# Four cross attentions of a fused transformer kernel: who adds masks and biases, and where the first unit starts

## Chip, cores and metric

One Trainium2 chip, all 8 of its cores, one launch. Each core works on its own 256 positions (queries) of one of the two batch entries; the cores exchange nothing. The metric is the device time in microseconds of the slowest core.

## Reference

Eight blocks stand one behind another, each `x = x + block(layernorm(x))`: four cross attentions over a context of 77 rows, each followed by a feed-forward network. `x` is (2, 1024, 256), the context (2, 77, 256).

```
x = x + L0_xattn(LN(x), ctx)          # 8 heads, no mask            (name xa, stage a)
x = x + L0_ffn(LN(x))                 # self attention + 2 experts  (stage s)
x = x + L1_xattn(LN(x), ctx, mask)    # 16 heads, mask per query    (xb, stage b)
x = x + L1_ffn(LN(x))                 # 8 experts, top 4            (f1)
x = x + L2_xattn(LN(x), ctx)          # 16 heads, relative bias     (xc, stage c)
x = x + L2_ffn(LN(x))                 # 8 experts, top 2            (f2)
x = x + L3_xattn(LN(x), ctx, mask)    # 16 heads, mask per key      (xd, stage d)
x = x + L3_ffn(LN(x))                 # fixed-point network         (f3)

# in one cross attention
scores = q @ k.T / sqrt(d)
L1: scores = where(mask == 0, -1e9, scores)
L2: scores = scores + bias[head, query, key]      # no division by sqrt(d)
L3: scores = where(mask == 0, -inf, scores)
out = softmax(scores) @ v @ wo + bo
```

## The kernel before

Everything is kept feature-major: `x`, `n` (the normed `x`) and `t` (the attention's output) are 128 partitions by 2 feature blocks by 256 positions (`TB`). The program is a row of regions: `a` (computed for all 1024 positions, width `TA`), `s`, `b`, `c` and `d` (width `TB`). In a region each part (a layer norm, a cross attention, the experts) puts its instructions into the streams of the engines in the order in which the parts are listed; an engine works through its stream strictly in that order and waits at semaphores.

Stages b, c and d begin alike: `layer_norm` (n6, n8, n10), in stage b then `biases_by_offset` (one matmul at L721, a copy by ScalarE at L727 for which TensorE waits, and a trip through DRAM that builds stage c's bias table), and then `cross_attention` (xb, xc, xd).

In `layer_norm` at width `TB`, TensorE computes means with a matrix of 1/256 (L250), then runs a function passed as `meanwhile` (here the keys of the context, L514, banks 4 and 5), then the variances (L264), then four matmuls that only keep it busy (`hold_clock`, L172, into bank 3; an fp32 matmul shows as two records, so four of them are x8 in a row). VectorE subtracts the mean (L308), ScalarE squares (L328) and computes the inverse root by Ln and Exp (L334, L339), VectorE multiplies (L315), and `n` is there.

In `cross_attention`, TensorE computes the values of the context (L521, and for a bias on them L523, bank 6), then the queries (L538, banks 0 and 1 at width `TB`), then two holding matmuls, and then waits for all that unit 0 to 3 will need: both query blocks copied by ScalarE (L618), both blocks of `k_diag` made by VectorE (L665), the values copied by ScalarE (L612), and in xd the mask. ScalarE's order is keys (L605), values (L612), queries (L618).

The attention itself runs over 4 units in stages b to d (two tiles of 128 queries times two groups of 8 heads). For a unit the scores are 2 matmuls of 128x308 (4 heads by 77 keys each) into two banks. The mask or bias depends on the attention: xb takes a minimum with a table `cap` on VectorE (L680, `adjust == "replace"`); xc adds its bias and xd its mask (`low`) on TensorE, with one more matmul with the identity for each matmul of scores (L558, L555). VectorE takes the maximum (L683) and subtracts it (L685), ScalarE takes the exponential (L632), TensorE transposes 8 heads into banks 4 and 5 (L566), and the two banks are copied to SBUF: in xb by ScalarE in one instruction of 77x1024 (L626, `low_heads == 8`), in xc and xd one by ScalarE and one by VectorE (L626, L695). TensorE then multiplies by ones and by the values (L582), ScalarE computes the reciprocal of the sums as Exp(-Ln) (L639, L641), and VectorE multiplies into `t` (L700). Step n of the loop holds the scores of unit n, the transposes of unit n-2 and the values of unit n-3; after the scores of unit 1 TensorE runs four holding matmuls (bank 7). Banks 0/1 and 2/3 take turns for the scores, so unit n waits until unit n-2 has been subtracted. When all units are done, the output projection begins (L236).

xa, in region a, has 8 heads and 8 times the units of 128 queries; it has no mask.

Of the kernel before, what the change touches and what calls it, by code (L numbers as in the profile page):

```python
# [22 lines left out]
P = 128  # L23
B, S, D = 2, 1024, 256
PARTS = CORES // B
TA = S
# [148 lines left out]
def layer_norm(r, m, name, src, dst, width, src_ready, gain=None, shift=None, linear_of=None, plus=None, plus_ready=always, plus_gain=None,  # L175
               meanwhile=None, then=None, prepared=False, again=None):
# [49 lines left out]
    def tensor(pe):  # L226
        if linear_of:
            operand, operand_ready, weight, _ = linear_of
            w = weight.get(pe) if isinstance(weight, Part) else m.weight(pe, *weight)
            for c in chunks:  # L230
                operand_ready(pe, (c + 1) * CW)
                if c >= 2:
                    pe.wait_ge(ready, per * (c - 1))
                for j in range(KD):
                    for k in range(KD):
                        mm = pe.matmul(m.ps[:, 4 + KD * (c % 2) + j, 0:CW], w[:, k, j * P:(j + 1) * P], operand[:, k, at(c)],  # L236
                                       start=k == 0, stop=k == KD - 1)
                mm.then_inc(projected, 1)
            if width == TB:
                hold_clock(pe, m, 3, 3)  # L240

        for c in chunks:
            if width == TA:
                there(pe, c)
                for k in range(KD):
                    mm = pe.matmul(m.ps[:, c, 0:CW], m.mean_w[:, :], src[:, k, at(c)], start=k == 0, stop=k == KD - 1)
                mm.then_inc(mean, 1)
            else:
                pe.wait_ge(halved, c + 1)
                pe.matmul(m.ps[:, c, 0:CW], m.mean_w[:, :], sq[:, c, 0, :], start=True, stop=True).then_inc(mean, 1)  # L250
        if meanwhile:
            meanwhile(pe)
        elif width == TB:
            hold_clock(pe, m, 3, 3)

        for c in chunks:
            if width == TA:
                pe.wait_ge(squared, c + 1)
                for k in range(KD):
                    mm = pe.matmul(m.ps[:, c, 0:CW], m.mean_w[:, :], sq[:, c, k, :], start=k == 0, stop=k == KD - 1)  # L260
                mm.then_inc(var, 1)
            else:
                pe.wait_ge(folded, c + 1)
                pe.matmul(m.ps[:, c, 0:CW], m.mean_w[:, :], sq[:, c, 0, :], start=True, stop=True).then_inc(var, 1)  # L264
        if width == TB:
            hold_clock(pe, m, 4, 3)
# [177 lines left out]
def cross_attention(r, m, name, src, src_ready, dst, width, heads, adjust, scale, bq, bk, bv, small, biases=None, context_first=False):  # L444
# [20 lines left out]
    low_heads = 8 if adjust == "replace" else 4  # L465
# [6 lines left out]
    if adjust == "replace":  # L472
        replaced, = r.semaphores(name, ["replaced"])
# [19 lines left out]
    if adjust == "replace":  # L493
        mask_i = small["mask_q"]
        cap = sb("cap", [P, NTL, S2])
    if adjust == "keep":
        mask_i, mask_c = small["mask_b"], small["mask_bT"]
        keep = sb("keep", [P, S2])
        low = sb("low", [P, 4, S2])
        keep_c = sb("keep_c", [S2, 1])  # L500
    if adjust == "bias":
        bias_t = biases.table

# [22 lines left out]
    def tensor(pe):  # L526
        if not context_first:
            keys_of_context(pe)
        values_of_context(pe)
        wq = m.weight(pe, name[1], "wq")  # L530

        for c in range(NCW):
            src_ready(pe, (c + 1) * CW)
            for j in range(KD):
                if c >= 2:
                    pe.wait_ge(q_evac, KD * (c - 2) + j + 1)
                for k in range(KD):
                    mm = pe.matmul(m.ps[:, KD * (c % 2) + j, 0:CW], wq[:, k, j * P:(j + 1) * P], src[:, k, c * CW:(c + 1) * CW],  # L538
                                   start=k == 0, stop=k == KD - 1)
                mm.then_inc(q_full, 1)  # L540
        if width == TB:
            hold_clock(pe, m, 2, 7)

        def scores_of(n):
            i, part = n // nr, n % nr
            if n >= 2:
                pe.wait_ge(s_sub, n - 1)
            for j in range(nj):
                fb, h = (hv * part + 4 * j) // hb, (hv * part + 4 * j) % hb
                to = m.ps[:, 2 * (n % 2) + j, 0:4 * S2]  # L550
                added = adjust in ("keep", "bias")
                mm = pe.matmul(to, qT[:, fb, i * P:(i + 1) * P], k_diag[:, fb, h:h + 4, :].rearrange("p h s -> p (h s)"),  # L552
                               start=True, stop=not added)
                if adjust == "keep":
                    mm = pe.matmul(to, m.ident[:, :], low[:, :, :].rearrange("p h s -> p (h s)"), start=False, stop=True)  # L555
                if adjust == "bias":
                    head = hv * part + 4 * j
                    mm = pe.matmul(to, m.ident[:, :], bias_t[:, i, head:head + 4, :].rearrange("p h s -> p (h s)"), start=False, stop=True)  # L558
# [11 lines left out]
        def values(n):  # L570
            turned(pe, n)
            if n >= 2:
# [13 lines left out]
        pe.wait_ge(q_evac, NCW * KD)  # L586
        pe.wait_ge(diag, KD)
        pe.wait_ge(kv_evac, KD + share)
        pe.wait_ge(val_set, 2 + share)
        if adjust == "keep":  # L590
            pe.wait_ge(adj, 3)
# [10 lines left out]
    def scalar(act):  # L602
# [12 lines left out]
        for c in range(NCW):  # L615
            for j in range(KD):
                act.wait_ge(q_full, KD * c + j + 1)
                act.activation(qT[:, j, c * CW:(c + 1) * CW], m.ps[:, KD * (c % 2) + j, 0:CW], ACT.Identity,  # L618
# [32 lines left out]
    def vector(dve):  # L651
        if adjust == "keep":
# [3 lines left out]
            dve.tensor_scalar(low[:, :, :], keep[:, :].unsqueeze(1).broadcast_to([P, 4, S2]), -1.0, BIG, ALU.add, ALU.mult).then_inc(adj, 1)  # L656
# [14 lines left out]
        def soft(n):  # L671
# [7 lines left out]
            if adjust == "replace":  # L679
                dve.tensor_tensor(s4, source, cap[:, i:i + 1, :].unsqueeze(1).broadcast_to([P, nj, 4, S2]), ALU.min).then_inc(replaced, 1)  # L680
# [26 lines left out]
    part.keys_of_context = keys_of_context  # L707
# [942 lines left out]
def build(nc, io, out):  # L1650
# [3 lines left out]
    with ExitStack() as ctx:  # L1654
# [180 lines left out]
        with region("b", TB) as r:  # L1835
            n6 = layer_norm(r, m, "n6", x, n, TB, always, meanwhile=lambda pe: xb.keys_of_context(pe))
# [8 lines left out]
        with region("c", TB) as r:  # L1845
            rh = r.buffer("rh", [P, KD, TB])
            square["r"] = r.buffer("square_r_sb", [P, 1, KD, D])[:, :, :, :]
            n8 = layer_norm(r, m, "n8", x, n, TB, always, meanwhile=lambda pe: xc.keys_of_context(pe))
# [8 lines left out]
        with region("d", TB) as r:  # L1857
            n10 = layer_norm(r, m, "n10", x, n, TB, always, meanwhile=lambda pe: xd.keys_of_context(pe))
# [110 lines left out]
```

## Time and profile before

| what | us |
|---|---|
| median of 3 runs | 642.58 |
| the 3 runs | 640.33, 642.58, 691.71 |
| the profiled execution | 637.39 |
| its slowest core (6), first to last instruction | 635.6 |
| its fastest core (4) | 625.1 |
| TensorE busy on core 6 | 593.5 (93% of the span) |
| VectorE, ScalarE busy on core 6 | 398.6 (63%), 331.8 (52%) |

The time of a run is that of the slowest core, with 1.8 us around the span of the profiled execution. Rows are of core 6 unless another is named. `PEclk` in the windows is the clock granted to TensorE as a share of 2.4 GHz; over the whole span it was 0.981 on core 6. A row of a window has, in order: from:to and length in us, busy us (and instructions) of PE, PEld, DVE, ACT and POOL, then PEclk, the busy share of the DMA engines and their GB/s. The engines are PE (TensorE matmul), PEld (its weight load), DVE (VectorE), ACT (ScalarE), POOL (GpSimd).

### The profile page before, as it was taken

Reading aid. Unit: us, or ns where it says so; the run is one execution under the profiler, and the core shown is the slowest. Engines: PE = TensorE matmul, PEld = TensorE weight load, DVE = VectorE, ACT = ScalarE, POOL = GpSimd, SP = SyncE. Lnnn points to the kernel's source line nnn. Section 1 sums busy time; section 2 is a strip of 40 time slices with the busy share of each in tenths; the row PEclk is TensorE's granted clock in tenths of the full one; section 3 lists DMA queues with packets and bytes.
Section 4 is the critical chain, followed back from the end, with each engine's and each line's share of the span. In section 5 each row is a group of like instructions: output and inputs, shape, how many; then the busy total and the mean of one; then the engine's idle time right before and its main releaser. Section 6 shows DMA issues by size and latency. Waiting matters only on the chain. (4 is left out here: it accounts for less than half of the span.)

```text
span 635.6 us, 12086 instructions; the slowest of 8 cores (625.1 to 635.6 us)
## 1 busy us (share of the span) xinstructions
PE 593.5 (93%) x4684; PEld 486.1 (76%) x4684; DVE 398.6 (63%) x836; ACT 331.8 (52%) x644; POOL 168.2 (26%) x147
## 2 busy tenths in 40 slices
PE   7999899999799999989889989999999999999975
PEld 6777689998355444439668989998788999997764
DVE  3448462767689999911465556766548677675565
ACT  4265364326326777774257556553358666632460
POOL 0200015000200000000004779960007798910020
PEclk9999899999899999999999989999999999999997
DMA  8750001200475000000980686454001975200000
GB/s 202 240 175 3 1 1 40 94 2 1 131 258 185 3 1 1 2 2 2 284 246 14 196 293 237 139 193 149 9 2 36 302 261 195 73 2 1 2 1 17
DMA packets 43822, 63.38 MB, mean 100 GB/s; under 512 B 7699, under 2 KB 36214, under 8 KB 43446
## 3 DMA queue, kind: packets, MB, share of 16 engines
q1 hardware_dynamic: 43766, 62.62, 31.1%
q8 instruction: 37, 0.61, 0.4%
q14 instruction: 19, 0.16, 0.1%
HBM read 58.87 MB, written 5.05 MB: 101 GB/s over the span
## 5 line engine op out<-in xcount | busy, mean ns | idle before, releaser
L936 POOL TENSOR_TENSOR f_w1l<-raw,f_w1h 128x512 fp32r<-128x512 f32 x56 | 70.5, 1295 | 92.9 <-ACT f_w1h L900 92.9
L1620 DVE TENSOR_REDUCE self_mp<-ps 128x1 f32<-128x512 f32 x128 | 81.1, 684 | 5.5 <-PE ps L1428 3.0
L1571 ACT ACTIVATE self_pr<-ps 128x1024 f32<-128x1024 f32 x64 | 65.3, 1024 | 26.2 <-PE ps L1518 26.2
L983 DVE CAST f_hh<-ps 128x256 fp32r<-128x256 f32 x112 | 47.2, 421 | 50.5 <-ACT ps L921 49.4
L942 POOL TENSOR_TENSOR f_w2l<-raw,f_w2h 128x512 fp32r<-128x512 f32 x56 | 72.0, 1317 | 2.9 <-ACT f_w2h L904 2.9
L818 PE MATMUL ps<-f_hh,f_w2h 128*128 128x256 f32 x224 | 64.1, 286 | 3.0 <-DVE f_hl L985 2.9
L818 PE MATMUL ps<-f_xh,f_w1h 128*128 128x256 f32 x224 | 64.9, 290 | 0.1
L921 ACT ACTIVATE ps<-ps,vec_sb 128x256 f32<-128x256 f32 x80 | 35.7, 448 | 54.2 <-PE ps L820 54.1
L819 PE MATMUL ps<-f_xl,f_w1h 128*128 128x256 f32 x224 | 63.8, 285 | 0.0
L820 PE MATMUL ps<-f_xh,f_w1l 128*128 128x256 f32 x224 | 63.8, 285 | 0.0
L820 PE MATMUL ps<-f_hh,f_w2l 128*128 128x256 f32 x224 | 63.7, 284 | 0.0
L819 PE MATMUL ps<-f_hl,f_w2h 128*128 128x256 f32 x224 | 63.6, 284 | 0.0
L985 DVE TENSOR_TENSOR f_hl<-ps,f_hh 128x256 fp32r<-128x256 f32 x112 | 47.5, 424 | 3.9
L818 PEld LDWEIGHTS ps<-f_hh,f_w2h 128*128 128x128 f32 x224 | 43.2, 193 | 3.8 <-DVE f_hl L985 3.8
L818 PEld LDWEIGHTS ps<-f_xh,f_w1h 128*128 128x128 f32 x224 | 43.4, 194 | 0.7 <-DVE f_xl L953 0.5
L819 PEld LDWEIGHTS ps<-f_xl,f_w1h 128*128 128x128 f32 x224 | 43.5, 194 | 0.1
L820 PEld LDWEIGHTS ps<-f_xh,f_w1l 128*128 128x128 f32 x224 | 43.4, 194 | 0.0
L819 PEld LDWEIGHTS ps<-f_hl,f_w2h 128*128 128x128 f32 x224 | 43.3, 193 | 0.0
L820 PEld LDWEIGHTS ps<-f_hh,f_w2l 128*128 128x128 f32 x224 | 43.2, 193 | 0.0
L1504 PE MATMUL ps<-self_pr,self_vg 128*16 128x256 f32 x512 | 39.8, 384 | 1.2 <-ACT self_pr L1571 0.6
L172 PE MATMUL ps<-ones,mean_w 128*128 128x128 f32 x262 | 38.1, 292 | 1.2 <-DVE quarters_off L1777 1.2
L1428 PE MATMUL ps<-self_kk,self_qg 32*128 32x512 f32 x128 | 39.1, 453 | 0.1
(355 smaller groups left out, 1277.9 us busy)
## 6 DMA issues: line engine op xcount, KB each, us to landing
raw<-in_f_w SPq DMA_DIRECT2D x38, 1024.0 KB, 8.9
raw<-in_fa_w SPq DMA_DIRECT2D x2, 1024.0 KB, 8.5
self_kk<-self_keys SPq DMA_DIRECT2D x1, 2048.0 KB, 11.0
bias_table<-bias_by_offset SPq DMA_DIRECT2D x2, 616.0 KB, 7.1
x_all<-in_xT SPq DMA_DIRECT2D x2, 512.0 KB, 6.0
square_a_sb<-in_square_a SPq DMA_DIRECT2D x1, 1024.0 KB, 12.9
square_slots<-in_square_s SPq DMA_DIRECT2D x1, 1024.0 KB, 18.7
self_keys<-in_keys_pad SPq DMA_DIRECT2D x1, 1024.0 KB, 15.2
```

What stands on the lines that cost most here:

```text
L172: pe.matmul(m.ps[:, bank, column:column + P], m.mean_w[:, :], m.ones[:, 0:P], start=True, stop=True)
L818: pe.matmul(out, st_h, mv_h, start=first, stop=False)
L819: pe.matmul(out, st_h, mv_l, start=False, stop=False)
L820: return pe.matmul(out, st_l, mv_h, start=False, stop=last)
L936: pool.tensor_tensor(piece1(w1l[:, s], q), piece1(raw1(e), q), piece1(w1h[:, s], q).bitcast(F32), ALU.subtract).then_inc(w1_split, 1)
L942: pool.tensor_tensor(piece2(w2l[:, s], q), piece2(raw2(e), q), piece2(w2h[:, s], q).bitcast(F32), ALU.subtract).then_inc(w2_split, 1)
L983: dve.tensor_copy(hh[:, f % RING, :], full).then_inc(h_high, 1)
L985: dve.tensor_tensor(hl[:, f % RING, :], full, hh[:, f % RING, :].bitcast(F32), ALU.subtract).then_inc(h_split, 1)
L1428: mm = pe.matmul(to, qg[of_head(j), g, i * P:(i + 1) * P], kk[of_head(j), g, half * BANK:(half + 1) * BANK], start=True, stop=True)
L1504: mm = pe.matmul(m.ps[ROWS * j:ROWS * j + COLS, 4, 0:TB], vg[:, kc, g * HG + j, :], pr[:, step // 2 % 2, kc % 2, j, :], start=kc == 0, sto ...
L1571: act.activation(pr[:, step // 2 % 2, :, heads[0]:heads[0] + 2, :].rearrange("p k h q -> p h k q"), m.ps[:, 2 * (step % 2):2 * (step % 2) ...
L1620: dve.tensor_reduce(mp[:, g % 2, i, j, half:half + 1], source, AX, ALU.max).then_inc(misc_free, 1)
```

## The change

- In n6, n8 and n10 the values of the context are computed right behind the variances (`behind`), in the place of the four holding matmuls. In stage b this puts them ahead of the bias matmul.
- At width `TB` the queries go to banks 2 and 3 (`q_bank`), the two holding matmuls behind them are gone, and the wait for everything is split: unit 0 waits for query block 0 and block 0 of `k_diag`, unit 1 for block 1 of both, and the values are waited for ahead of unit 0's values. In xa the order and the banks stay, and the wait for the values stands at unit 0's values there too.
- xc and xd no longer add bias and mask on TensorE. VectorE adds the bias table (xc) or takes the minimum with a table of one row of 77 (xd), from PSUM to SBUF, and takes maximum and difference from there, as xb did.
- In xc and xd ScalarE copies both banks of transposes in one instruction.

```diff
--- before
+++ after
-               meanwhile=None, then=None, prepared=False, again=None):
+               meanwhile=None, behind=None, then=None, prepared=False, again=None):
...
             else:
                 pe.wait_ge(folded, c + 1)
                 pe.matmul(m.ps[:, c, 0:CW], m.mean_w[:, :], sq[:, c, 0, :], start=True, stop=True).then_inc(var, 1)
-        if width == TB:
+        if behind:
+            behind(pe)
+        elif width == TB:
             hold_clock(pe, m, 4, 3)
     def halve(eng):
...
-    low_heads = 8 if adjust == "replace" else 4
+    low_heads = 8 if adjust else 4
...
-    if adjust == "replace":
+    if adjust:
...
-        cap = sb("cap", [P, NTL, S2])
+    if adjust in ("keep", "replace"):
+        cap = sb("cap", [P, NTL if adjust == "replace" else 1, S2])
...
-        low = sb("low", [P, 4, S2])
...
+    def q_bank(c, j):
+        return KD * (c % 2 if width == TA else 1) + j
...
-        values_of_context(pe)
+            values_of_context(pe)
...
                 if c >= 2:
                     pe.wait_ge(q_evac, KD * (c - 2) + j + 1)
                 for k in range(KD):
-                    mm = pe.matmul(m.ps[:, KD * (c % 2) + j, 0:CW], wq[:, k, j * P:(j + 1) * P], src[:, k, c * CW:(c + 1) * CW],
+                    mm = pe.matmul(m.ps[:, q_bank(c, j), 0:CW], wq[:, k, j * P:(j + 1) * P], src[:, k, c * CW:(c + 1) * CW],
                                    start=k == 0, stop=k == KD - 1)
                 mm.then_inc(q_full, 1)
-        if width == TB:
-            hold_clock(pe, m, 2, 7)
         def scores_of(n):
             i, part = n // nr, n % nr
+            if width == TB and n < KD:
+                pe.wait_ge(q_evac, n + 1)
+                pe.wait_ge(diag, n + 1)
             if n >= 2:
                 pe.wait_ge(s_sub, n - 1)
             for j in range(nj):
                 fb, h = (hv * part + 4 * j) // hb, (hv * part + 4 * j) % hb
                 to = m.ps[:, 2 * (n % 2) + j, 0:4 * S2]
-                added = adjust in ("keep", "bias")
                 mm = pe.matmul(to, qT[:, fb, i * P:(i + 1) * P], k_diag[:, fb, h:h + 4, :].rearrange("p h s -> p (h s)"),
-                               start=True, stop=not added)
-                if adjust == "keep":
-                    mm = pe.matmul(to, m.ident[:, :], low[:, :, :].rearrange("p h s -> p (h s)"), start=False, stop=True)
-                if adjust == "bias":
-                    head = hv * part + 4 * j
-                    mm = pe.matmul(to, m.ident[:, :], bias_t[:, i, head:head + 4, :].rearrange("p h s -> p (h s)"), start=False, stop=True)
+                               start=True, stop=True)
             mm.then_inc(s_full, 1)
         def turn(n):
...
         def values(n):
             turned(pe, n)
+            if n == 0:
+                pe.wait_ge(kv_evac, KD + share)
+                pe.wait_ge(val_set, 2 + share)
             if n >= 2:
                 pe.wait_ge(o_evac, n - 1)
...
                                            start=s == 0, stop=s == share - 1)
             mm.then_inc(o_full, 1)
-        pe.wait_ge(q_evac, NCW * KD)
-        pe.wait_ge(diag, KD)
-        pe.wait_ge(kv_evac, KD + share)
-        pe.wait_ge(val_set, 2 + share)
-        if adjust == "keep":
-            pe.wait_ge(adj, 3)
+        if width == TA:
+            pe.wait_ge(q_evac, NCW * KD)
+            pe.wait_ge(diag, KD)
         for n in range(NU + LAG + 1):
             if n < NU:
                 scores_of(n)
...
-                act.activation(qT[:, j, c * CW:(c + 1) * CW], m.ps[:, KD * (c % 2) + j, 0:CW], ACT.Identity,
+                act.activation(qT[:, j, c * CW:(c + 1) * CW], m.ps[:, q_bank(c, j), 0:CW], ACT.Identity,
...
-            dve.tensor_scalar(low[:, :, :], keep[:, :].unsqueeze(1).broadcast_to([P, 4, S2]), -1.0, BIG, ALU.add, ALU.mult).then_inc(adj, 1)
+            dve.tensor_scalar(cap[:, 0, :], keep[:, :], 2 * BIG, -BIG, ALU.mult, ALU.add).then_inc(adj, 1)
+            dve.wait_ge(adj, 3)
...
             if n >= 2:
                 dve.wait_ge(exp_done, n - 1)
             source = m.ps[:, 2 * (n % 2):2 * (n % 2) + nj, 0:4 * S2].rearrange("p j (h s) -> p j h s", s=S2)
-            if adjust == "replace":
-                dve.tensor_tensor(s4, source, cap[:, i:i + 1, :].unsqueeze(1).broadcast_to([P, nj, 4, S2]), ALU.min).then_inc(replaced, 1)
+            if adjust:
+                if adjust == "bias":
+                    dve.tensor_tensor(s4, source, by_bank(bias_t[:, i, n % nr * hv:(n % nr + 1) * hv, :]), ALU.add).then_inc(replaced, 1)
+                else:
+                    caps = cap[:, i:i + 1, :] if adjust == "replace" else cap[:, 0:1, :]
+                    dve.tensor_tensor(s4, source, caps.unsqueeze(1).broadcast_to([P, nj, 4, S2]), ALU.min).then_inc(replaced, 1)
                 dve.wait_ge(replaced, n + 1)
                 source = s4
             dve.tensor_reduce(mx4, source, AX, ALU.max).then_inc(s_max, 1)
...
-    part.keys_of_context = keys_of_context
+    part.keys_of_context, part.values_of_context = keys_of_context, values_of_context
...
-            n6 = layer_norm(r, m, "n6", x, n, TB, always, meanwhile=lambda pe: xb.keys_of_context(pe))
+            n6 = layer_norm(r, m, "n6", x, n, TB, always, meanwhile=lambda pe: xb.keys_of_context(pe),
+                            behind=lambda pe: xb.values_of_context(pe))
...
-            n8 = layer_norm(r, m, "n8", x, n, TB, always, meanwhile=lambda pe: xc.keys_of_context(pe))
+            n8 = layer_norm(r, m, "n8", x, n, TB, always, meanwhile=lambda pe: xc.keys_of_context(pe),
+                            behind=lambda pe: xc.values_of_context(pe))
...
-            n10 = layer_norm(r, m, "n10", x, n, TB, always, meanwhile=lambda pe: xd.keys_of_context(pe))
+            n10 = layer_norm(r, m, "n10", x, n, TB, always, meanwhile=lambda pe: xd.keys_of_context(pe),
+                            behind=lambda pe: xd.values_of_context(pe))
...
```

## Rows read from the trace of the kernel before

**Rows 1.** Chain that ended last, cross attention of stage d: start us, us, what

```profile
590.50 0.52 PE ps L552 x2
...
592.62 0.81 DVE xd_mx L683
```

**Rows 2.** Windows (columns as told above): loops of b and c, front of c

```profile
314.00:331.00 17.00, 14.55 (x189) 11.23 (x190) 10.18 (x15) 8.62 (x16) 0.00 (x0) 1.00 0.88 266
...
449.00:467.00 18.00, 17.47 (x206) 14.07 (x205) 9.83 (x15) 7.41 (x16) 0.00 (x0) 1.00 0.01 2
...
444.00:449.00 5.00, 4.97 (x22) 3.96 (x22) 1.85 (x4) 1.29 (x5) 0.00 (x0) 0.79 0.27 94
```

**Rows 3.** Timeline, stage b: start us, us, engine line op out<-in xcount [idle]

```profile
307.54 1.06 PE L172 MATMUL ps<-ones,mean_w 128*128 128x128 f32 x8
...
308.53 0.73 PE L721 MATMUL ps<-hot_sb,rel_sb 32*16 32x332 f32 x2
...
309.29 0.44 ACT L727 ACTIVATE by_off<-ps 16x332 f32<-16x332 f32 x1 [0.79 <-PE ps L721]
...
309.78 1.09 PE L521 MATMUL ps<-square_slots,context 128*77 128x256 f32 x4 [0.53 <-ACT by_off L727]
...
311.38 1.99 PE L538 MATMUL ps<-n,square_slots 128*128 128x256 f32 x8
...
312.55 0.47 ACT L618 ACTIVATE xb_qT<-ps,vec_sb 128x256 f32<-128x256 f32 x1 [0.56 <-PE ps L538]
...
313.21 0.61 PE L172 MATMUL ps<-ones,mean_w 128*128 128x128 f32 x4
...
313.94 2.34 PE L552 MATMUL ps<-xb_k_diag,xb_qT 128*128 128x308 f32 x8
...
330.36 2.29 PE L236 MATMUL ps<-t,square_slots 128*128 128x128 f32 x16
```

**Rows 4.** Timeline, stage c of the slowest core (6)

```profile
442.83 1.91 PE L172 MATMUL ps<-ones,mean_w 128*128 128x128 f32 x8
...
446.18 1.89 PE L538 MATMUL ps<-n,square_slots 128*128 128x256 f32 x8
...
448.54 0.79 PE L552 MATMUL ps<-xc_k_diag,xc_qT 128*128 128x308 f32 x2
...
466.23 2.28 PE L236 MATMUL ps<-t,square_slots 128*128 128x128 f32 x16
```

**Rows 5.** Timeline, front of stage c on core 0

```profile
443.53 0.76 DVE L315 TENSOR_TENSOR n<-n,rs_c 128x256 f32<-128x256 f32 x2 [1.18 <-ACT rs_c L339]
...
444.49 1.91 PE L538 MATMUL ps<-n,square_slots 128*128 128x256 f32 x8
...
446.88 0.79 PE L552 MATMUL ps<-xc_k_diag,xc_qT 128*128 128x308 f32 x2
```

**Rows 6.** Timeline, stage d

```profile
577.26 1.06 PE L172 MATMUL ps<-ones,mean_w 128*128 128x128 f32 x8
...
578.06 0.76 DVE L315 TENSOR_TENSOR n<-n,rs_d 128x256 f32<-128x256 f32 x2 [1.18 <-ACT rs_d L339]
...
579.69 1.99 PE L538 MATMUL ps<-n,square_slots 128*128 128x256 f32 x8
...
582.25 0.79 PE L552 MATMUL ps<-xd_k_diag,xd_qT 128*128 128x308 f32 x2
...
599.94 2.28 PE L236 MATMUL ps<-t,square_slots 128*128 128x128 f32 x16
```

**Rows 7.** One line's instructions: min/median/max ns, first and last start us

```profile
L680 DVE TENSOR_TENSOR xb_sc<-ps,xb_cap x4: 790/792/799, 315.3 to 322.4; 128x616 f32<-128x616 f32 x4
...
L683 DVE TENSOR_REDUCE xc_mx<-ps x4: 798/799/800, 450.9 to 458.9; 128x8 f32<-128x616 f32 x4
```

**Rows 8.** Groups by line and shape: busy us, mean ns, idle before

```profile
L626 ACT ACTIVATE xb_room_T<-ps 77x1024 f32<-77x1024 f32 x4 | 4.0, 1005 | 0.7 <-PE ps L566 0.7
...
L695 DVE COPY xc_room_T<-ps 77x512 f32<-77x512 f32 x4 | 2.7, 682 | 0.3 <-PE ps L566 0.3
```

## Prediction

> **What bounds the kernel now.** The sums over the span come first: TensorE is busy 93% of it, VectorE and ScalarE much less, so time is won where TensorE's stream gets shorter or where TensorE waits. The change touches only the three cross attentions of stages b, c and d (16 to 18 us each of 636) and the few microseconds ahead of them, so the second view is the chain that ended last. In stage d it runs through TensorE's own queue: scores, mask matmul, scores, mask matmul, and only behind unit 3's scores through VectorE [rows 1]. Its pairs of score records and of mask records, 0.52 us each, alternate. The windows say the same for stage c: 17.47 of 18.00 us busy, where the loop of stage b, whose mask is already on VectorE, has 14.55 of 17.00 [rows 2]. The third view is the timeline of the three fronts: what stands between the normed `n` and the first scores.
>
> A part that lies on this path gives its whole length back, because the experts behind b and c are bound by TensorE and start when they are reached, and behind d only the last network follows. So the sum is three fronts and two loops.
>
> **Loops of xc and xd.** From the first score matmul to the first matmul of the output projection stage c takes 466.23 - 448.54 = 17.69 us [rows 4] and stage d 599.94 - 582.25 = 17.69 [rows 6]; stage b takes 330.36 - 313.94 = 16.42 [rows 3]. After the change c and d have, unit by unit, the instruction list of b: one table operation from PSUM, maximum and difference from SBUF, one copy of 77x1024. I take b's loop as their forecast: 17.69 - 16.42 = **1.27 us each, 2.54 together**.
>
> Why not the 4.2 us that go from TensorE (16 records of bias at 0.26)? Because the limit moves. VectorE gains a pass of 0.79 us per unit and loses a copy of 0.68 [rows 7, 8]; its three passes of 0.80 give the pace of b, (322.4 - 315.3)/3 = 2.37 us, against (458.9 - 450.9)/3 = 2.67 in c now [rows 7]. Three steps at 0.30 are 0.9. Unit 0's scores are complete after 4 records and not 8, 1.04 earlier, of which the extra pass takes 0.79 back: 0.25. The last 0.12 is a tail with one copy to wait for. ScalarE's copy grows to 1.005 us; in b this holds with 0.7 us of waiting in all [rows 8], so it is inside the template.
>
> The bias add is not in the trace: its table is a full 616 elements per partition where b's is 77 broadcast over heads. Nearest is the minimum of the same output shape, also one operand from PSUM and one from SBUF, 792 ns [rows 7]. It can't be shorter than this pass of 616 elements by more than a few ns, since the maximum, with one operand, takes 799. Above, I bound it by the 1.005 us of the ScalarE copy of 1024 elements [rows 8]. At that end 4 units cost 4 x 0.21 = 0.85 us, in c alone. I take 0.79: same form, same count. Xd's table gets cheaper to build (77 for 308 columns), ahead of `k_diag` on VectorE; nobody waits for that now, so it counts as nothing. It would cost some tenths if the first scores had to wait for `k_diag`.
>
> **Fronts.** Two things change. Behind the queries, TensorE now goes through two holding matmuls and the wait for query block 1: from the first query matmul to the first scores it takes 313.94 - 311.38 = 2.56 us in b and d, 2.39 on core 0 in c [rows 3, 5, 6]. After it, scores of unit 0 need only block 0. That block's copy begins 1.17 us behind the first query matmul and takes 0.47 [rows 3], so it is there at 1.64, ahead of the queue: the eight query records issue in 313.21 - 311.38 = 1.83 us [rows 3]. So 1.83 decides: 0.73 in b, 0.73 in d, 0.56 in c. Unit 1's wait, for block 1 and the second `k_diag`, falls behind unit 0's scores (four records, 1.0 us) and is over by then.
>
> Ahead of the queries, the values take the place of holding matmuls; how much that gives depends on when `n` is ready.
> - d: values take 1.6 us (311.38 - 309.78 in b, with the bias row) [rows 3]. Started at 577.26 they end at 578.86; `n` is complete at 578.06 + 0.76 = 578.82 [rows 6]. Queries at 578.95 for 579.69: **0.74**.
> - c: without a bias row `n` is complete on core 0 at 444.29 and queries already begin at 444.49 [rows 5]: **0 to 0.1**, because cover was all the holding matmuls were. On core 6 TensorE was at its lower level here, the granted clock 0.79 between 444 and 449 [rows 2], the eight holding records took 1.91 us instead of 1.06 [rows 3, 4], and the queries began only at 446.18, far behind `n`. Removing work from a slow stretch is worth more: I put 0.7 to 0.8 more on such a core.
> - b: now bias matmul at 308.53, copy from 309.29 for 0.44, values 309.78, queries 311.38. After: values 307.54 to 309.14, bias matmul, copy 0.76 later, queries at 309.14 + 1.25 = 310.39: **0.99**. ScalarE's key copy (and `k_diag` behind it) shifts by 0.6 us, to be complete near 310.9 and 312.4; unit 0 needs the first half, at 311.6, and starts at 312.2.
>
> Fronts together: b 1.72, c 0.6, d 1.47, so 3.8 us; 4.5 with core 6's slow stretch.
>
> **What costs nothing.** The moved wait for values falls to unit 0's values, three steps later. In xa nothing but that wait moves, and the query copies waited for there end behind the values' copy. Nothing is put into SP's or POOL's queue, taken from it or moved past it. The DMA engines are idle in c's loop (share 0.01) and at 0.88 in b's [rows 2]; what runs there last is the bias table, which nobody reads before c, so the earlier start of b's experts meets no load. The two added waits of VectorE, for its own table and its own minimum, hold back only VectorE's next pass and are inside b's pace.
>
> **Sum.** 2.54 + 3.8 = 6.3, with 0.7 for the slow stretch of core 6 7.0; I take 6.4. Against the profiled execution: 637.39 - 6.4 = 631.0. The other runs shown lie higher, 640.33 and 642.58 (the median). The middle of 637.39, 640.33 and 642.58 is 640.33, so I forecast 640.33 - 6.4 = **634 us**; against the median this is -1.3%. A difference under 2% can't be told from no change by a measurement like this.
>
> **A rule that speaks against it.** With the identity and holding matmuls gone, TensorE gets gaps between its bursts in c and d. Stage b's loop has them, 14.55 us busy in 17.00, at granted clock 1.00 [rows 2]. The Trainium skill, TensorE: Matmul & The Clock Gate, section "A second HAM failure mode: psum-queue depth-cycling", says that short idle spells between groups of matmuls, while they cycle through banks of PSUM, can make the clock swing between its two levels; if so, c and d would lose what the first rival below gives. The trace of b, same pattern, doesn't show it.
>
> **Rivals.**
> 1. *The clock falls in the thinner loops (slower).* Place: xc and xd, from the first scores on. Price: at 1.2 GHz the same holding records took 1.91 for 1.06 us [rows 3, 4], so a microsecond of TensorE's work costs 0.8 more. The gain of 6.4 is used up at 8 us of such work, out of about 28 in both loops (2 x 14). All of it: +22, 640.3 - 6.4 + 22 = 656 us. For it: core 6 falls in the front of c even with the holding matmuls. Against it: b's loop [rows 2]. 4 in 100.
> 2. *The fronts stay.* If the first scores wait as before, for a query copy stuck behind the values on ScalarE, or the fronts fall to the low level without their cover (each such fall costs about 1.7 us as in c: 0.85 for the holding records, as much for the values). Only loops count then: 637.8. Margin 1.83 against 1.64 is thin in b and d, but a miss costs tenths. 14 in 100.
> 3. *The loops stay.* With an add of 1.1 us or more VectorE's pace is c's old one and the bias side gains nothing: 634 + 1.3 to 2.5, 635 to 636.5. 8 in 100.
> 4. *It does not reach the slowest core.* Which core is last, and where its clock dips fall, changes by some microseconds from run to run (cores span 625.1 to 635.6). A gain of 6 can look like none, 641, or like 10, 630. 16 in 100, both sides.
>
> **Chances and range.** 58 in 100 for 631 to 637 around 634; the rest as above. The range of eight in ten reaches from 628 (slow stretches of front c vanish too, run as quick as the profiled one) to 641 (fronts and some luck lost). Faster by over 2% means below 629.7: 0.09. Slower by over 2%: 0.04, the first rival. Within: 0.87.
>
> **What will show it.** In the changed profile: no L172 behind the queries of b to d, L538 to the first L552 in 1.8 to 1.9 us; the first L552 to L236 in 16.4 us in all three stages; the add near 0.80 us, its starts 2.37 apart; ScalarE's copy 77x1024 in c and d; values ahead of the bias matmul in b; granted clock 1.00 in the loops. I'm wrong if the loops of c and d take over 17 us, if the add takes over 0.9, or if the clock falls where matmuls were removed.

## The result, and the profile after

| | before | changed |
|---|---|---|
| median | 641.46 us (4 runs) | 629.48 us (4 runs) |
| ratio, 95% interval | | 0.9868 [0.9825, 0.9911] |
| the same again, on another chip | | 0.9858 [0.9805, 0.9912] |

The change makes the kernel faster by 1.3%, 8.5 us of 641.5 by the ratio; the interval runs from 5.7 to 11.2 us. In some executions of either kernel, cores of one die run at a lower clock; the ratio leaves such runs out and the medians hold them (they lie 12.0 us apart, 10.9 without the highest run of each kernel), and the profiled execution of the changed kernel (639.31 us) is one of them, its cores 6 and 7 at 0.81 of full clock from 341 to 502 us, so that its rows are taken from core 2. The forecast was 634 us and 6.4 us less.

The cores of that execution, from first to last instruction, with mean granted clock:

```profile
core 2: 620.5 us, clock 0.988
...
core 6: 637.5 us, clock 0.936
```

Busy time by engine (core 6): 68 TensorE records fewer than before, which are 32 of bias and mask (16 in each of xc and xd) and 36 of holding matmuls.

```profile
PE 597.9 (94%) x4616; PEld 489.8 (77%) x4616; DVE 397.3 (62%) x836; ACT 335.2 (53%) x644; POOL 168.1 (26%) x147
```

**Stage b**, timeline of core 2 (start us, us, engine, line), against [rows 3]. The values (L527, with a bias row behind them) now stand ahead of the bias-table matmul (L727), for whose copy (L733) TensorE still waits; behind it come queries and scores.

```profile
307.00 1.03 PE L527 MATMUL ps<-square_slots,context 128*77 128x256 f32 x4
...
307.81 0.76 DVE L317 TENSOR_TENSOR n<-n,rs_b 128x256 f32<-128x256 f32 x2 [1.18 <-ACT rs_b L341]
...
308.54 0.73 PE L727 MATMUL ps<-hot_sb,rel_sb 32*16 32x332 f32 x2
...
309.31 0.44 ACT L733 ACTIVATE by_off<-ps 16x332 f32<-16x332 f32 x1 [1.34 <-PE ps L727]
...
309.80 1.99 PE L544 MATMUL ps<-n,square_slots 128*128 128x256 f32 x8 [0.53 <-ACT by_off L733]
...
311.63 2.24 PE L558 MATMUL ps<-xb_k_diag,xb_qT 128*128 128x308 f32 x8
...
327.95 2.29 PE L236 MATMUL ps<-t,square_slots 128*128 128x128 f32 x16
```

Queries to scores 311.63 - 309.80 = 1.83 us (2.56 before), scores to output projection 327.95 - 311.63 = 16.32 (16.42), and `n`, ready at 307.81 + 0.76 = 308.57, to the queries 1.23. Before (core 6), `n` was ready at 308.34 + 0.76 = 309.10 and the queries began at 311.38 [rows 3], 2.28 later:

```profile
308.34 0.76 DVE L315 TENSOR_TENSOR n<-n,rs_b 128x256 f32<-128x256 f32 x2 [1.18 <-ACT rs_b L339]
```

**Stage c**, the same view, against [rows 4, 5], with ScalarE's copy of query block 0 (L619) and VectorE's add (L683):

```profile
437.40 0.76 DVE L317 TENSOR_TENSOR n<-n,rs_c 128x256 f32<-128x256 f32 x2 [1.18 <-ACT rs_c L341]
...
438.31 1.96 PE L544 MATMUL ps<-n,square_slots 128*128 128x256 f32 x8 [0.68 <-DVE n L317]
...
439.44 0.38 ACT L619 ACTIVATE xc_qT<-ps 128x256 f32<-128x256 f32 x1 [1.29 <-PE ps L544]
...
440.11 2.24 PE L558 MATMUL ps<-xc_k_diag,xc_qT 128*128 128x308 f32 x8
...
441.34 0.80 DVE L683 TENSOR_TENSOR xc_sc<-ps,bias_table 128x616 f32<-128x616 f32 x1 [1.76 <-PE ps L558]
...
456.43 2.29 PE L236 MATMUL ps<-t,square_slots 128*128 128x128 f32 x16
```

The copy is over at 439.82, 0.29 us ahead of the scores (0.20 in b and 0.19 in d): TensorE's queue decides, not the wait. The loop takes 456.43 - 440.11 = 16.32 us for 17.69.

**Stage d**, against [rows 6]: 0.14, 1.80 and 16.32 us.

```profile
567.92 0.76 DVE L317 TENSOR_TENSOR n<-n,rs_d 128x256 f32<-128x256 f32 x2 [1.18 <-ACT rs_d L341]
...
568.82 1.96 PE L544 MATMUL ps<-n,square_slots 128*128 128x256 f32 x8
...
570.62 2.24 PE L558 MATMUL ps<-xd_k_diag,xd_qT 128*128 128x308 f32 x8
...
586.94 2.29 PE L236 MATMUL ps<-t,square_slots 128*128 128x128 f32 x16
```

The add, the minimum and the copy of both banks (min/median/max ns, first and last start), against [rows 7, 8]:

```profile
L683 DVE TENSOR_TENSOR xc_sc<-ps,bias_table x4: 793/793/800, 441.3 to 448.5; 128x616 f32<-128x616 f32 x4
...
L686 DVE TENSOR_TENSOR xd_sc<-ps,xd_cap x4: 792/792/800, 571.9 to 579.0; 128x616 f32<-128x616 f32 x4
...
L627 ACT ACTIVATE xc_room_T<-ps x4: 1001/1003/1020, 446.8 to 454.3; 77x1024 f32<-77x1024 f32 x4
```

The dense bias costs what the broadcast mask does, 793 ns, and its starts are (448.5 - 441.3)/3 = 2.4 us apart. In c's loop TensorE is busy 13.84 of 16.30 us, at full clock, where it was 17.47 of 18.00 [rows 2]:

```profile
440.10:456.40 16.30, 13.84 (x185) 10.54 (x183) 10.19 (x15) 8.54 (x15) 0.00 (x0) 1.00 0.00 2
```

The bill (what each segment gained), from fronts and loops without a low stretch, which is one in which TensorE's granted clock is at 1.2 GHz; each is the same within 0.02 us on every such core:

```
us                         b               c               d          gained
n ready to queries    2.28 -> 1.23    0.20 -> 0.15    0.87 -> 0.15     1.82
queries to scores     2.56 -> 1.83    2.39 -> 1.80    2.56 -> 1.80     2.08
scores to projection 16.42 -> 16.32  17.69 -> 16.32  17.69 -> 16.32    2.84
                                                         together      6.74
```

Outside these segments nothing got shorter. From the first matmul of b's output projection (L236) to the first means of stage c's layer norm (L250) the quickest core takes 106.00 us in both kernels, and the mean of the undisturbed cores is 106.7 before and 106.8 after; from c to d these are 108.2 in both, and 108.7 and 108.9; from d to the end the quickest takes 33.52 in both. Core 4 before, then core 4 of the changed kernel:

```profile
326.13 2.29 PE L236 MATMUL ps<-t,square_slots 128*128 128x128 f32 x16
...
432.13 0.71 PE L250 MATMUL ps<-sq_c,mean_w 128*128 128x128 f32 x4 [1.06 <-DVE sq_c L272]
```

```profile
329.39 2.29 PE L236 MATMUL ps<-t,square_slots 128*128 128x128 f32 x16
...
435.39 0.71 PE L250 MATMUL ps<-sq_c,mean_w 128*128 128x128 f32 x4 [1.06 <-DVE sq_c L274]
```

Every core, before and after, has low stretches ahead of stage b, and that part took 300.9 to 306.5 us before and 304.3 to 307.1 in the changed kernel.

### The profile page after: what moved, and what is told of

It is laid out like the page before. It is cut to its first block and busy times, and to the rows that moved or that the text cites. A ratio compares the mean times of both kernels' runs of the same rounds, so it can differ in the third digit from the quotient of the medians.

```text
span 637.5 us, 11946 instructions; the slowest of 8 cores (620.5 to 637.5 us)
## 1 busy us (share of the span) xinstructions
PE 597.9 (94%) x4616; PEld 489.8 (77%) x4616; DVE 397.3 (62%) x836; ACT 335.2 (53%) x644; POOL 168.1 (26%) x147
## 5 line engine op out<-in xcount | busy, mean ns | idle before, releaser
L824 PE MATMUL ps<-f_xh,f_w1h 128*128 128x256 f32 x224 | 67.3, 300 | 0.0
L825 PE MATMUL ps<-f_hl,f_w2h 128*128 128x256 f32 x224 | 65.9, 294 | 0.0
L824 PEld LDWEIGHTS ps<-f_hh,f_w2h 128*128 128x128 f32 x224 | 46.3, 207 | 0.6 <-DVE f_hl L991 0.6
L825 PEld LDWEIGHTS ps<-f_xl,f_w1h 128*128 128x128 f32 x224 | 46.4, 207 | 0.2
L824 PEld LDWEIGHTS ps<-f_xh,f_w1h 128*128 128x128 f32 x224 | 46.4, 207 | 0.2
L826 PEld LDWEIGHTS ps<-f_xh,f_w1l 128*128 128x128 f32 x224 | 46.4, 207 | 0.0
L825 PEld LDWEIGHTS ps<-f_hl,f_w2h 128*128 128x128 f32 x224 | 46.3, 207 | 0.0
L826 PEld LDWEIGHTS ps<-f_hh,f_w2l 128*128 128x128 f32 x224 | 46.3, 207 | 0.0
L927 ACT ACTIVATE ps<-ps 128x256 f32<-128x256 f32 x56 | 20.6, 368 | 43.9 <-PE ps L826 43.9
L1524 PEld LDWEIGHTS ps<-self_qm,self_kk 32*128 32x128 f32 x256 | 18.9, 183 | 26.3 <-issue 22.1
```

What stands on the lines that cost most here:

```text
L824: pe.matmul(out, st_h, mv_h, start=first, stop=False)
L825: pe.matmul(out, st_h, mv_l, start=False, stop=False)
L826: return pe.matmul(out, st_l, mv_h, start=False, stop=last)
L927: act.activation(full, full, func, bias=bias).then_inc(h_raw, 1)
L1524: mm = pe.matmul(m.ps[:, 2 * (step % 2) + row, part * TB:(part + 1) * TB], kk[of_head(j), g, kc * P:(kc + 1) * P], qm[of_head(j), g % 2, : ...
```

## Experiments

The table holds what each kernel did to the same segments (us, cores without a low stretch; `n` ready to queries, queries to scores, loop), read from its timelines like those above.

```
                    b                    c                    d
before         2.28  2.56  16.42   0.20  2.39  17.69   0.87  2.56  17.69
changed        1.23  1.83  16.32   0.15  1.80  16.32   0.15  1.80  16.32
e1 loops       2.28  2.56  16.42   0.20  2.39  16.42   0.87  2.56  16.42
e2 fronts      1.23  1.83  16.32   0.15  1.80  17.58   0.15  1.80  17.58
e3 table       2.28  2.56  16.42   0.20  2.39  17.21   0.87  2.56  17.21
e4 copy        2.28  2.56  16.42   0.20  2.39  17.86   0.87  2.56  17.86
e5 second pass 1.23  1.83  16.32   0.15  1.80  16.32   0.15  1.80  19.65
e6 full wait   1.23  2.56  16.42   0.15  2.44  16.42   0.15  2.53  16.42
e8 cover kept  2.32  1.83  16.32   0.19  1.76  16.32   0.97  1.73  16.32
e7 tail        1.23  1.83  15.48   0.15  1.80  15.48   0.15  1.80  15.48
```

**e1_loops_only.** The kernel before with only the part of the change that touches the loops (cut; the minimum for xd's mask moves in the same way):

```diff
-    low_heads = 8 if adjust == "replace" else 4
+    low_heads = 8 if adjust else 4
...
-                if adjust == "bias":
-                    head = hv * part + 4 * j
-                    mm = pe.matmul(to, m.ident[:, :], bias_t[:, i, head:head + 4, :]...)
...
+                if adjust == "bias":
+                    dve.tensor_tensor(s4, source, by_bank(bias_t[...]), ALU.add).then_inc(replaced, 1)
```

> Tables on VectorE and one copy for both banks in c and d, fronts as in the kernel before. Theory (fronts and loops are separate and add up): first scores to output projection 16.4 us in b, c and d (16.42 in b as before, 17.69 to 16.4 in c and d), fronts unchanged (L538 to first L552 2.56, 2.39, 2.56 us), so 2.5 to 2.7 us in all. Rival (the loops gain only because their scores begin before VectorE and ScalarE are through with the fronts' work): c and d stay above 17 us with the old fronts.

Measured: 16.42 in all three, the loop of b to 0.01 us, fronts unchanged; 632.21 us beside 637.69, one undisturbed run of each. Loops and fronts are separate, and b's loop was the right template. Stage c, core 2, first scores (L551) and output projection:

```profile
447.74 2.34 PE L551 MATMUL ps<-xc_k_diag,xc_qT 128*128 128x308 f32 x8
...
464.17 2.29 PE L236 MATMUL ps<-t,square_slots 128*128 128x128 f32 x16
```

**e2_fronts_only.** The changed kernel with bias, mask and second copy put back (`low_heads = 8 if adjust == "replace" else 4`, the identity matmuls, no table pass).

> Values moved, queries in banks 2 and 3, split wait, no holding matmuls in the three fronts; bias and mask stay on TensorE and the second copy on VectorE. Theory: n to queries 1.23, 0.15 and 0.15 us and queries to scores 1.83, 1.80 and 1.80 us in b, c and d, as in the changed kernel; loops 17.7 less at most 0.1 in c and d, 16.3 to 16.4 in b; 3.9 us in all. Rival: with longer TensorE loops the earlier start is lost again in unit 0, loops of c and d grow to 18 us or more.

Measured: the fronts of the changed kernel, loops of 17.58; 632.19 beside 637.69, one run of each. Each half gives about as much as the forecast had it, and they add: 2.54 (e1) and 3.90 + 0.32, of which the 0.32 are 0.10 to 0.11 in each loop.

**e3_table_only.** The table on VectorE, but `low_heads` as before, so that VectorE keeps its copy of the second bank.

> Bias and mask go to VectorE in c and d, but VectorE keeps its copy of the second bank; fronts as before. Theory (VectorE becomes the bound, and giving the copy to ScalarE is what pays for the added pass): loops of c and d 17.2 to 18.0 us, little or nothing gained, since VectorE then has 3 passes and a copy, 3.1 us, in each step from unit 2 on. Rival (the gain is TensorE's 16 fewer records, the copy doesn't matter): 16.3 to 16.6 us as with both.

**e4_copy_only.** The kernel before with one line changed: `low_heads = 8 if adjust else 4`.

> Only the copy of both banks moves to ScalarE in c and d; bias and mask stay on TensorE, fronts as before. Theory (TensorE bounds this loop): 17.4 to 17.8 us in c and d, a change of at most 0.3 from 17.69. Rival (the copy of VectorE was what delayed its maximum): under 17.2 us.

Measured: the table alone brings 0.48 a loop (17.21), the copy alone costs 0.17 (17.86, 0.06 above the expected range), both bring 1.27. The loop of e4 in stage c, core 2:

```profile
441.37 0.79 PE L552 MATMUL ps<-xc_k_diag,xc_qT 128*128 128x308 f32 x2
...
459.23 2.29 PE L236 MATMUL ps<-t,square_slots 128*128 128x128 f32 x16
```

So the two belong together: with the copy left on VectorE its last step takes 448.62 - 445.66 = 2.96 us instead of 2.37. Starts of the maximum (L682) and the copy between them (L694), e3, stage c, core 2:

```profile
445.66 0.80 DVE L682 TENSOR_REDUCE xc_mx<-xc_sc 128x8 f32<-128x616 f32 x1
...
447.20 0.68 DVE L694 COPY xc_room_T<-ps 77x512 f32<-77x512 f32 x1
...
448.62 0.80 DVE L682 TENSOR_REDUCE xc_mx<-xc_sc 128x8 f32<-128x616 f32 x1
```

And e3 showed what the forecast's first rival names. In 6 of its 16 loops of c and d TensorE's clock fell inside the loop, which then took 17.8 to 21.5 us; the one run took 640.69 us beside 637.69, in the mean of its cores 632.4 beside 630.4. Windows of core 5 in stage d (from:to, length, busy PE, PEld, DVE, ACT, POOL, then granted clock): busy 6.42 of 9.00 us at full clock, and behind that the lower level, 1.2 GHz, almost throughout.

```profile
584.00:593.00 9.00, 6.42 (x37) 4.75 (x35) 8.60 (x12) 2.85 (x5) 0.00 (x0) 1.00 0.00 0
593.00:606.00 13.00, 12.76 (x154) 10.52 (x153) 4.43 (x9) 4.51 (x12) 0.00 (x0) 0.52 0.01 1
```

It isn't certain to happen. Core 1 began this loop 7.0 us earlier; in the same part of it TensorE was busy 6.42 of 9.00 us too, and there the clock held and the loop took 17.21:

```profile
577.00:586.00 9.00, 6.42 (x37) 4.78 (x35) 8.58 (x12) 2.83 (x5) 0.00 (x0) 1.00 0.00 0
```

In the six loops the fall came 9.1 to 10.9 us behind the first scores, at or soon after the loop's longest idle stretch of TensorE, 1.76 us, in which it waits for the exponential. The other ten loops have the same idle stretch. In the changed kernel that place has 0.45 us and the longest in the loop is 0.80. Core 5:

```profile
592.11 1.07 PE L560 MATMUL ps<-ident_sb,xd_room 128*77 128x128 f32 x8 [1.76 <-ACT xd_room L626]
```

**e5_second_pass_in_d.** The changed kernel, with this in xd (the waits for it are cut):

```diff
...
+                if adjust == "keep":
+                    dve.tensor_tensor(s4, s4, caps.unsqueeze(1).broadcast_to([P, nj, 4, S2]), ALU.min).then_inc(replaced, 1)
```

> The changed kernel with the minimum of xd done twice on VectorE (from SBUF the second time; the result is the same). Theory (VectorE's three passes set the pace of the loop): starts of the minimum 3.2 us apart instead of 2.37, loop of d 16.32 + 4 x 0.8 = 19.5 us; b and c stay at 16.32. Rival (ScalarE's 2.3 us per step or TensorE sets it, VectorE has slack): under 17.5 us.

Measured: 19.65, that is 3.33 us more for four passes of 0.80 with their gaps; b and c stayed. VectorE has no slack in this loop. Its minimum (L686), core 1, starts 3.2 us apart:

```profile
572.80 0.80 DVE L686 TENSOR_TENSOR xd_sc<-ps,xd_cap 128x616 f32<-128x616 f32 x1 [1.24 <-PE ps L558]
...
576.02 0.79 DVE L686 TENSOR_TENSOR xd_sc<-ps,xd_cap 128x616 f32<-128x616 f32 x1
...
579.23 0.79 DVE L686 TENSOR_TENSOR xd_sc<-ps,xd_cap 128x616 f32<-128x616 f32 x1
```

Five of the eight loops of d took 21.1 to 21.5 us instead. Their clock fell 16.9 to 17.3 us behind the first scores, again soon after the loop's longest idle stretch of TensorE (1.63 us, the same in the three loops that kept their clock). Core 3, at 1.00 from 590 to 592 us and at 0.50 from 592 to 594:

```profile
591.16 1.16 PE L567 MATMUL ps<-ident_sb,xd_room 128*77 128x128 f32 x8 [1.63 <-ACT xd_room_T L627]
```

**e6_full_wait.** The changed kernel, unit 0 waiting for everything:

```diff
-                pe.wait_ge(q_evac, n + 1)
-                pe.wait_ge(diag, n + 1)
+                pe.wait_ge(q_evac, KD)
+                pe.wait_ge(diag, KD)
```

> The changed kernel, but unit 0 waits for both query blocks and both halves of k_diag as before; the holding matmuls stay out. Theory (the wait cost the 0.6 to 0.7 us, the holding matmuls only filled it): L544 to first L558 2.5 to 2.6 us in b and d, 2.3 to 2.4 in c. Rival (the holding matmuls were in the way, the split of the wait gives nothing): 1.8 to 1.9 as in the changed kernel.

Measured: 2.56, 2.44 and 2.53 (c a little above the expected 2.3 to 2.4). The wait was the cost; the holding matmuls only filled it. Stage d, core 2: the scores start when the second query copy is over.

```profile
569.28 1.97 PE L544 MATMUL ps<-n,square_slots 128*128 128x256 f32 x8
...
571.28 0.47 ACT L619 ACTIVATE xd_qT<-ps,vec_sb 128x256 f32<-128x256 f32 x1 [0.39 <-PE ps L544]
...
571.81 2.34 PE L558 MATMUL ps<-xd_k_diag,xd_qT 128*128 128x308 f32 x8 [0.56 <-ACT xd_qT L619]
```

It also accounts for the 0.10 us that b's loop gained without any change to it: scores that start behind an idle moment take 2.34 for the eight records, those in the stream 2.24, and with the wait back the loop is 16.42 again.

**e8_cover_kept.** The changed kernel with the four holding matmuls put back:

```diff
             behind(pe)
+            hold_clock(pe, m, 4, 3)
```

> The changed kernel with the four holding matmuls put back behind the values. Theory (they take their own 0.9 us where nothing hides them, and the low level of the clock in the fronts comes and goes without regard to them): n to queries 2.1 to 2.3 us in b, 0.3 to 0.5 in c, 0.9 to 1.1 in d; 2 to 6 of the 24 fronts still touch a stretch at 1.2 GHz. Rival (they are what keeps the clock up in the fronts): 0 or 1 of 24, no stretch of 6.8 us.

Measured: 2.32, 0.19 and 0.97 to the queries, 1.8 us lost over the three fronts against the changed kernel (a little comes back behind the queries); c was expected at 0.3 to 0.5 and lost next to nothing. Stage d, core 2, `n` ready at 568.64 and the queries (L545) 0.97 later:

```profile
567.88 0.76 DVE L318 TENSOR_TENSOR n<-n,rs_d 128x256 f32<-128x256 f32 x2 [1.18 <-ACT rs_d L342]
...
569.61 1.89 PE L545 MATMUL ps<-n,square_slots 128*128 128x256 f32 x8
```

2 of 24 fronts touched a low stretch, both short. One run is little, so I counted over all profiles how long each front took beyond its undisturbed length (from the first instruction of the layer norm to the first scores; the four fronts at 0.81 throughout left out):

```
fronts                                            all  +0.7 to 1.7 us  +3 us or more  mean per front
with the four holding matmuls (before, e1, e3, e4, e8)  120        13              1          0.21 us
without them (changed twice, e2, e5, e6, e7 twice)      164        19             14          0.43 us
```

So the expectation, that low stretches come and go without regard to the holding matmuls, held for the short ones (11% against 12%); the long ones are 1 in 120 against 14 in 164. Six of the 14, in stage b, reached into the loop as well and cost 0.6 to 1.1 us there, which the means leave out. This is what one looks like, stage d of the changed kernel, core 0: the variances are followed by values at half speed (1.91 us for 1.03), and the queries take 3.74 instead of 1.96.

```profile
569.37 1.91 PE L527 MATMUL ps<-square_slots,context 128*77 128x256 f32 x4
...
572.27 3.74 PE L544 MATMUL ps<-n,square_slots 128*128 128x256 f32 x8
```

The window around it, at a granted clock of 0.66:

```profile
566.00:576.00 10.00, 9.02 (x31) 6.30 (x32) 4.58 (x14) 3.40 (x11) 0.77 (x4) 0.66 0.01 2
```

By these means the changed kernel gives back some 0.22 us a front, 0.7 us a core, of its 6.7. Keeping the matmuls would cost 1.8 for that, so they are rightly gone. That their absence causes the long stretches is not shown: the groups differ in more than these matmuls, and the one pair that differs in nothing else, e8 and the changed kernel, has 0 of 24 against 5 of 44 fronts, few enough for chance. Low stretches also gather in single executions: e1, with the old fronts, had none in 24, and e3, with the same fronts, 5.

**e7_tail.** A further version. At the loop's end the last transposes waited for ScalarE's copy of the unit before, since all go through banks 4 and 5, and ScalarE had the reciprocals of an older unit ahead of that copy.

```diff
+    def turn_bank(u):
+        return 0 if width == TB and u == NU - 1 else 4
...
-            if n >= 1:
+            if n >= 1 and turn_bank(n) == turn_bank(n - 1):
                 turned(pe, n - 1)
...
# scalar, width TB: Ln and Exp of unit n-3 now stand ahead of the exponential of unit n
```

> A version meant to be faster: in b, c and d the transposes of the last unit go to banks 0 and 1, so they need not wait for ScalarE's copy of the unit before, and ScalarE computes the reciprocals ahead of the exponential. Theory (the end of the loop is a chain of transposes and copies through two banks): loops 15.1 to 15.4 us, 1.0 to 1.2 less in each of b, c and d, 3.3 in all. Rival (the tail is bound by ScalarE's own queue, which gets no shorter): 16.0 us or more.

Measured: 15.48 in all three loops, 0.84 less and not 1.0 to 1.2. In the changed kernel the last transposes (stage c, core 2) had waited 0.80 us for the copy:

```profile
453.24 1.07 PE L567 MATMUL ps<-ident_sb,xc_room 128*77 128x128 f32 x8 [0.80 <-ACT xc_room_T L627]
```

Here the exponential (L637) is over at 453.50 and the transposes (L571) start at 454.19, while the copy (L631) of the unit before still runs. In the 0.69 us between, TensorE works through the values of an older unit (L590), which stand ahead of the transposes in its stream; and ScalarE then waits 0.38 us for the transposes before its last copy. So this last piece is held by TensorE's order and not by ScalarE's queue, as the rival had it. Which of the version's two parts, the banks or ScalarE's order, brought the 0.84 was not tried apart.

```profile
452.78 0.72 ACT L637 ACTIVATE xc_room<-xc_sc 128x616 f32<-128x616 f32 x1 [0.22 <-DVE xc_sc L699]
...
453.40 1.00 ACT L631 ACTIVATE xc_room_T<-ps 77x1024 f32<-77x1024 f32 x1
...
453.64 0.62 PE L590 MATMUL ps<-xc_room_T,xc_val 77*32 77x128 f32 x16
...
454.19 1.10 PE L571 MATMUL ps<-ident_sb,xc_room 128*77 128x128 f32 x8
...
455.32 1.02 ACT L631 ACTIVATE xc_room_T<-ps 77x1024 f32<-77x1024 f32 x1 [0.38 <-PE ps L571]
```

**e9_tail_timed and e10_changed_timed** time that version and the changed kernel side by side.

> The same program as e7_tail, timed. Theory (what the segments give adds up to the time of a core, and the slowest core follows): 6.75 us of the change and 3 x 0.84 of the tail, 9.3 us in all, ratio to the kernel before 0.983 to 0.987; below that of the changed kernel by 0.003 to 0.005. Rival (the slowest core is set by where its clock stretches fall, shorter stages don't reach it): within 0.002 of the changed kernel.

> The changed kernel as it is, timed beside the one before it. Theory: 6.75 us off each core, ratio 0.987 to 0.991. Rival (the first measurement's 8.5 us are real, and some 2 us come from outside the three attentions): 0.985 to 0.987.

Measured: 0.9836 [0.9761, 0.9910] for the tail version and 0.9858 [0.9805, 0.9912] for the changed kernel. Both are faster than before. 0.9858 stands in the range of e10's rival (some 2 us from outside the three attentions), with an interval that covers the theory's 0.987 to 0.991 as well; the stretches outside them, which are no shorter than before (above), speak against a gain in the program there. The two kernels can't be told apart by the slowest core, where the medians are 629.3 and 628.7 us, so e9's difference of 0.003 to 0.005 was not seen. The mean over all eight cores does separate them, on six undisturbed runs before and three of each version: 630.3 before, 623.0 changed, 620.8 with the tail, so 7.3 and a further 2.2 us where the segments say 6.7 and 2.5. Which core is slowest depends in good part on the low stretches that it met (in e9's profile 616.3 us at a mean clock of 0.989 against 629.7 at 0.976), and that lottery, 625.05 to 631.45 us over the undisturbed runs of one kernel, hides 2.

## Why the prediction was right

- *TensorE's stream bounds the loops of c and d.* Right: e4, which relieves VectorE and loads ScalarE, gains nothing (17.86).
- *Loops 1.27 each, from b's loop.* Right: e1 gives 1.27 exactly; in the changed kernel 1.37, because the split wait also spares the start-up of the first scores (e6). This 0.10 in each of three loops was not in the sum. The parts of the 1.27, in e1, came out as 0.20 for the earlier start (forecast 0.25), 0.88 for the three steps (0.9) and 0.20 for the tail (0.12). The steps are borne out only as a sum: from maximum to maximum they took 2.07, 2.97 and 2.95 us before and 2.37 each after, so the first got longer and the other two gained 0.6 each.
- *The add costs 0.79.* Right, 0.793; the upper bound of 1.005 was far off.
- *Fronts 1.72, 0.6 and 1.47.* Measured 1.78, 0.64 and 1.48. The place of each was right too: 1.83 by TensorE's queue, with the copy of block 0 there 0.20 us ahead of it (forecast 0.19).
- *0.7 for core 6's slow stretch, taken in part.* The term that failed. For a short stretch it was priced right: in c it costs 0.85 us now and 1.63 before, 0.78 less. But it took for granted that a front without the holding matmuls meets only such stretches. Long ones of 3 us and more appeared, and the mean loss per front rose from 0.21 to 0.43 us. Rival 2 priced a fall at 1.7 us; the long ones are twice that. The last of the prediction's own signs of being wrong, the clock falling where matmuls were removed, did come in the fronts: two of d's in the profile of the changed kernel lost 3.1 us each. It took too little to turn the sum.
- *Rival 1, the clock in the thinner loops.* It did not come in the changed kernel: granted clock 1.00 at 13.84 of 16.30 us on an undisturbed core, and no fall began in any of its loops, though one low stretch that began in b's front in e10's profile reached 1.8 us into the loop and cost it 0.9. The Trainium skill names such a swing of the clock (TensorE: Matmul & The Clock Gate, "A second HAM failure mode: psum-queue depth-cycling"); the trace of the changed loops does not have it. The fall itself is near: e3 and e5, whose loops leave TensorE idle for longer, lost 0.6 to 4.3 us to it in each of 11 of 24 loops. Whether the cycling through banks has a part in that, no run here separates from the idle time. The 4 in 100 were about the changed loop; for a kernel with the table alone they would have been far too few.
- *The time.* Forecast 634 us and -6.4; measured 629.5 by the median and -8.5 by the ratio (5.7 to 11.2). 629.5 lies below the inner range of 631 to 637 and inside that of eight in ten. The starting point of 640.33 was right to about 1 us. 6.74 us are shown segment by segment. That the sum of 6.4 comes so near has some luck in it, as two misses partly cancel: it had 0.32 too little for the loops, and it counted slow stretches as a small gain where by the means above they took some 0.7. The rest of up to 2 us is not shown. The parts of the program outside the segments are no shorter than before, which leaves where the low stretches fell, and on that no run here tells the two kernels apart.

## What to carry to other kernels

When work moves from one engine to another, look for a stage of the same program that already has the new form: its timeline forecasts the loop better than a sum of durations, here to 0.1 us (of the 4.2 us that left TensorE's stream in each loop, 1.37 came back as time). Move the compensation with the work: the table on VectorE was worth 0.48 us a loop alone, and 1.27 with the copy taken off VectorE. Split a wait for everything into what the next instruction needs; matmuls that merely fill such a wait hide what it costs.

## What the hardware showed beyond that

The same stream of instructions can keep the full clock on one core and lose it on another. Between 1.2 and 10.2 us behind the first scores TensorE was busy 6.42 of 9.00 us in all 16 loops of c and d in e3; six of them then fell to 1.2 GHz and grew by up to 4.3 us, ten did not. In the changed kernel it was busy 7.49 us in that stretch (core 2, stage c, row below), and of the 264 loops of b, c and d in these profiles that are not e3's or e5's longer ones, none had a fall begin inside it. In all eleven that did, it came at or soon after the loop's longest idle stretch of TensorE, 1.76 us in e3 and 1.63 in e5.

```profile
441.31:450.31 9.00, 7.49 (x68) 5.44 (x67) 8.69 (x12) 3.97 (x5) 0.00 (x0) 1.00 0.01 2
```

And low stretches differ in length: a front lost 0.7 to 1.7 us to a short one and 3.1 to 4.5 to a long one. A count of how often the clock falls misses that.
